# A decoder layer on one core: the layer norms' scaling moved from ScalarE to GpSimd

## The diff under test

The four scalings of each norm are made by GpSimd, right behind its constants, with one `tensor_scalar` (multiply, add) for each 128x128 tile. On TensorE, ScalarE, VectorE and SyncE the other instructions are partly put in another order. GpSimd waits for the scaling of the chunk before, ahead of new constants; the store of the output waits for the store before it. The products and sums of the scan keep their order but for one: product 3 goes ahead of sum 2 and of the third norm. ScalarE's order is also changed in the softplus: its first exponential comes right behind its first half. VectorE makes the third norm's statistics ahead of the expert weights.

```diff
 # GpSimd
 def ln_consts(c, i):
                 pool.wait_ge(ln_step[i], at(c, LN_STEPS, LN_STEPS))
+                pool.wait_ge(ln_out[i], at(c, 4, 0))
                 pool.tensor_tensor(rs, var, eps[:], ALU.add).then_inc(ln_const[i], 1)
...
+            def ln_scale(c, i, dst):
+                pool.wait_ge(ln_const[i], at(c, 4, 4))
+                for t in range(NT):
+                    pool.tensor_scalar(dst[:, t, :], dst[:, t, :], ln_rs[:, i, t:t + 1], ln_shift[:, i, t:t + 1],
+                                       ALU.mult, ALU.add).then_inc(ln_out[i], 1)
...
                 if M is not None:
                     ln_consts(M, 1)
+                    ln_scale(M, 1, x2)
...
                 if A is not None:
                     ln_consts(A, 0)
+                    ln_scale(A, 0, x1)
                 if M is not None:
                     x2t_rest(M)
                 if S is not None:
                     add(S, 1 - p, 1)
+                    product(S, 3)
                     add(S, 1 - p, 2)
                 if O is not None:
                     ln_consts(O, 2)
-                if S is not None:
-                    product(S, 3)
+                    ln_scale(O, 2, acc[:, p])
+                if S is not None:
                     product(S, 4)
 # ScalarE
-            def ln_scale(c, i, dst, t):
-                if t == 0:
-                    act.wait_ge(ln_const[i], at(c, 4, 4))
-                act.activation(dst[:, t, :], dst[:, t, :], ACT.Identity, scale=ln_rs[:, i, t:t + 1],
-                               bias=ln_shift[:, i, t:t + 1]).then_inc(ln_out[i], 1)
...
-                if M is not None:
-                    ln_scale(M, 1, x2, 0)
-                    ln_scale(M, 1, x2, 1)
-                    ln_scale(M, 1, x2, 2)
-                    ln_scale(M, 1, x2, 3)
                 if O is not None:
                     gelu(O, 24)
                     gelu(O, 25)
+                if A is not None:
+                    k_part(A, 0)
                 if M is not None:
                     x2t_copy(M)
-                if A is not None:
-                    k_part(A, 0)
...
                 if F is not None:
                     softplus_part(F, p, 0, 0)
                     softplus_part(F, p, 0, 1)
+                    softplus_exp(F, p, 0)
...
 # VectorE
             def ln_stats(c, i, src, made, made_at):
...
+                if i == 2:
+                    dve.wait_ge(ln_const[i], at(c, 4, 0))
...
                 if O is not None:
                     combine(O, p, 7)
-                if M is not None:
-                    weigh_experts(M, 1 - p)
-                if O is not None:
-                    ln_stats(O, 2, acc[:, p], acc_done, y_count(O, "e7"))
-                if S is not None:
-                    scan_input(S, 1 - p, 5)
+                    ln_stats(O, 2, acc[:, p], acc_done, y_count(O, "e7"))
+                if S is not None:
+                    scan_input(S, 1 - p, 5)
+                if M is not None:
+                    weigh_experts(M, 1 - p)
 # TensorE, one place of about twenty
                 if O is not None:
                     hidden(it, O, 28)
+                    project(O, 6, 0)
                     hidden(it, O, 29)
-                    project(O, 6, 0)
 # SyncE
             def store_out(O, p):
                 sp.wait_ge(ln_out[2], at(O, 4, 4))
+                sp.wait_ge(stored, at(O, 16, 0))
                 sp.dma_start(out[O], acc[:, p]).then_inc(stored, 16)
```

More of the change, by code:

```diff
@@ L335, in iteration @@
                     load_c(S, 1 - p, 5)
+                    load_c(S, 1 - p, 6)
+                    load_c(S, 1 - p, 7)
+                    load_c(S, 1 - p, 8)
                 if A is not None:
@@ L346, in iteration @@
                     load_c(S, 1 - p, 13)
+                    load_c(S, 1 - p, 14)
                     load_xt(S, it, p)
-                    load_c(S, 1 - p, 14)
-                if A is not None:
-                    load_ctx(A)
-                if S is not None:
                     load_c(S, 1 - p, 15)
@@ L354, in iteration @@
                     load_c(F, p, 0)
+                if A is not None:
+                    load_ctx(A)
+                if F is not None:
                     load_c(F, p, 1)
                     load_c(F, p, 2)
+                    load_c(F, p, 3)
                 if O is not None:
                     store_out(O, p)
-                if F is not None:
-                    load_c(F, p, 3)
             for it in range(min(START.values()), CHUNKS + max(START.values())):
@@ L610, in iteration @@
                     hidden(it, O, 30)
-                    hidden(it, O, 31)
+                if A is not None:
+                    out_proj(it, A, p, 0)
+                if O is not None:
                     project(O, 6, 1)
                 if A is not None:
-                    out_proj(it, A, p, 0)
                     out_proj(it, A, p, 1)
@@ L618, in iteration @@
                     project(O, 6, 3)
+                    hidden(it, O, 31)
                 if S is not None:
@@ L625, in iteration @@
                     x_proj(it, F, p, 0)
-                    x_proj(it, F, p, 1)
                 if S is not None:
                     broadcast_b(S, 1 - p, 4)
+                if F is not None:
+                    x_proj(it, F, p, 1)
                 if O is not None:
                     project(O, 7, 0)
-                    project(O, 7, 1)
-                if M is not None:
-                    hidden(it, M, 0)
                 if A is not None:
@@ L636, in iteration @@
                 if O is not None:
+                    project(O, 7, 1)
                     project(O, 7, 2)
-                    project(O, 7, 3)
                 if M is not None:
+                    hidden(it, M, 0)
                     hidden(it, M, 1)
@@ L642, in iteration @@
                     q_proj(it, A, 0)
+                if O is not None:
+                    project(O, 7, 3)
+                if M is not None:
+                    hidden(it, M, 2)
+                    hidden(it, M, 3)
                 if S is not None:
@@ L655, in iteration @@
                     scores(it, A, 0, 1)
+                if F is not None:
+                    dt_proj(it, F, 0)
                 if S is not None:
@@ L659, in iteration @@
                     project(M, 0, 1)
-                if F is not None:
-                    dt_proj(it, F, 0)
                 if A is not None:
@@ L682, in iteration @@
                     probs_transposed(it, A, 0, 0)
+                    probs_transposed(it, A, 0, 1)
                 if S is not None:
                     broadcast_b(S, 1 - p, 8)
-                if A is not None:
-                    probs_transposed(it, A, 0, 1)
                 if M is not None:
@@ L701, in iteration @@
                     hidden(it, M, 11)
+                    project(M, 1, 3)
+                    hidden(it, M, 12)
                 if A is not None:
                     probs_transposed(it, A, 1, 1)
+                if M is not None:
+                    hidden(it, M, 13)
+                    hidden(it, M, 14)
                 if S is not None:
                     broadcast_b(S, 1 - p, 10)
[L706 to L709, removed]
                 if A is not None:
@@ L732, in iteration @@
                 if S is not None:
+                    broadcast_b(S, 1 - p, 11)
                     z_half(it, S, 1 - p, 0)
@@ L739, in iteration @@
                     z_half(it, S, 1 - p, 1)
+                    broadcast_b(S, 1 - p, 12)
                 if A is not None:
@@ L742, in iteration @@
                     values(it, A, 2, 1)
-                if S is not None:
-                    broadcast_b(S, 1 - p, 12)
                 if M is not None:
@@ L750, in iteration @@
                     hidden(it, M, 17)
+                    project(M, 3, 0)
+                    project(M, 3, 1)
+                if S is not None:
+                    broadcast_b(S, 1 - p, 13)
                 if A is not None:
                     probs_transposed(it, A, 3, 1)
[L753 to L760, removed]
                 if X is not None:
                     x_tap(it, X, 1 - p, 0, 3)
+                if M is not None:
+                    hidden(it, M, 18)
+                if X is not None:
                     x_tap(it, X, 1 - p, 0, 2)
-                    x_tap(it, X, 1 - p, 0, 1)
+                if M is not None:
+                    project(M, 3, 2)
+                    hidden(it, M, 19)
                 if S is not None:
                     broadcast_b(S, 1 - p, 14)
-                if M is not None:
-                    project(M, 3, 2)
                 if X is not None:
+                    x_tap(it, X, 1 - p, 0, 1)
                     x_tap(it, X, 1 - p, 0, 0)
@@ L774, in iteration @@
                 if M is not None:
+                    hidden(it, M, 20)
                     project(M, 3, 3)
-                    hidden(it, M, 20)
```

(92 more changed lines are left out.)

7 lines of the change are left out of this document (removed).

## What the kernel has to compute

```python
def _layernorm(x, axis=-1, eps=1e-05):
    m = jnp.mean(x, axis=axis, keepdims=True)
    v = jnp.var(x, axis=axis, keepdims=True)
    return (x - m) / jnp.sqrt(v + eps)
...
x = _layernorm(x + mamba(x))          # 256 inner channels, 16 states, h = dA * h + dBx per token, y = sum over states of h * C
x = _layernorm(x + xattn(x, ctx))     # 16 heads of 8, softmax over 64 keys
x = _layernorm(x + moe(x))            # 8 experts, top 2, 128 -> 512 -> gelu -> 128; all experts are computed and weighted
```

## The kernel as it stood

| | before |
|---|---|
| median of 3 runs | 1769.87 us (1767.46 to 1773.14) |
| profiled execution | 1774.29 us, span 1772.5 us |
| TensorE busy | 1613.0 us (91%) |
| VectorE busy | 1497.4 us (84%) |
| ScalarE busy | 1509.6 us (85%) |
| GpSimd busy | 1345.9 us (76%) |
| chain that ended last | ScalarE 31%, TensorE 30%, VectorE 16%, issue 14%, GpSimd 8% |

### Its profile

The page is one execution under the profiler, slowest core; times in us unless marked ns, Lnnn a source line. Parts: engine busy times, 40 slices in busy tenths (PEclk is TensorE's granted clock), DMA queues, the critical chain, the costliest instruction groups (busy, mean ns, idle before and its releaser), DMA issues.

```text
span 1772.5 us, 32087 instructions
## 1 busy us (share of the span) xinstructions
PE 1613.0 (91%) x11432; PEld 1209.0 (68%) x11432; DVE 1497.4 (84%) x2280; ACT 1509.6 (85%) x2311; POOL 1345.9 (76%) x743
## 2 busy tenths in 40 slices
PE   6347689999999999999999999999999999999997
PEld 2114357777777777777777777777777777777876
DVE  3988999898989999898979999899989999994321
ACT  4555679999999999999989999999999998987652
POOL 0899979797978979796968979697878979793000
PEclk8566889999999999999999999999999999999999
DMA  4111112121211212121112112121112112110000
GB/s 166 46 56 60 54 49 61 43 61 49 63 35 61 61 49 66 44 61 50 61 37 62 60 48 68 37 66 36 58 55 61 60 44 60 49 55 1 7 1 13
DMA packets 47194, 91.88 MB, mean 52 GB/s; under 512 B 5424, under 2 KB 5424, under 8 KB 46768
## 3 DMA queue, kind: packets, MB, share of 16 engines
q1 hardware_dynamic: 47024, 89.66, 16.2%
HBM read 84.92 MB, written 4.72 MB: 51 GB/s over the span
## 4 chain that ended last, share of the span: by engine, by line
ACT 31%; PE 30%; DVE 16%; issue 14%; POOL 8%; ACTq 0%; DVEq 0%; POOLq 0%
PE y_ps L399 10%; ACT hid L838 5%; ACT decay L829 5%; DVE state L1312 5%; DVE in_ps L1305 4%; POOL state L1504 4%; ACT L838 4%; ACT L829 4%; PE a_ps L424 3%; POOL ysum L1513 3%; DVE du L1355 3%; PE h_ps L389 3%; PE a_ps L546 2%; PE h_ps L391 2%; ACT x L844 2%
## 5 line engine op out<-in xcount | busy, mean ns | idle before, releaser
L1504 POOL TENSOR_TENSOR state<-state,c_all 128x1024 f32<-128x1024 f32 x256 | 628.9, 2462 | 188.6 <-DVE state L1312 186.7
L1513 POOL TENSOR_TENSOR ysum<-ysum,state 128x1024 f32<-128x1024 f32 x256 | 615.7, 2405 | 21.7 <-POOL state L1504 0.9
L1312 DVE TENSOR_TENSOR_SCAN state<-decay,in_ps 128x1024 f32<-128x1024 f32 x256 | 584.1, 2282 | 30.6 <-ACT decay L829 10.4
L399 PEld LDWEIGHTS y_ps<-w2s,hid 128*128 128x128 f32 x4096 | 491.2, 192 | 59.6 <-issue 36.6
L399 PE MATMUL y_ps<-w2s,hid 128*128 128x128 f32 x4096 | 515.8, 277 | 8.9 <-DVE acc L1288 8.1
L829 ACT ACTIVATE decay<-dt,par 128x504 f32<-128x504 f32 x512 | 336.4, 705 | 26.4 <-DVE state L1312 25.1
L1305 DVE TENSOR_TENSOR in_ps<-b_ps,du 128x1024 f32<-128x1024 f32 x256 | 313.2, 1224 | 36.7 <-PE b_ps L577 33.7
L838 ACT ACTIVATE hid<-h_ps,par 128x512 f32<-128x512 f32 x256 | 176.9, 691 | 79.1 <-PE h_ps L391 77.6
L577 PE MATMUL b_ps<-bc,select_r 128*128 128x512 f32 x256 | 145.3, 568 | 67.1 <-DVE in_ps L1305 59.4
L838 ACT ACTIVATE hid<-f_ps,par 128x512 f32<-128x512 f32 x256 | 177.0, 691 | 7.0 <-PE f_ps L391 6.2
L1288 DVE SCALAR_TENSOR_TENSOR acc<-y_ps,par,acc 128x128 f32<-128x128 f32 x448 | 124.5, 340 | 63.3 <-PE y_ps L399 63.3
(11 more groups left out here) (130 smaller groups left out, 2644.0 us busy)
## 6 DMA issues: line engine op xcount, KB each, us to landing
c_all<-c_rows SPq DMA_DIRECT2D x256, 256.0 KB, 3.2
xt<-x_t SPq DMA_DIRECT2D x16, 256.0 KB, 3.5
ctxs<-ctx_t SPq DMA_DIRECT2D x16, 256.0 KB, 4.0
xtok<-x_tok SPq DMA_DIRECT2D x16, 256.0 KB, 4.2
out<-acc SPq DMA_DIRECT2D x16, 256.0 KB, 3.4
hid<-w SPq DMA_DIRECT2D x1, 2048.0 KB, 9.8
w2s<-w SPq DMA_DIRECT2D x1, 2048.0 KB, 14.2
par<-params SPq DMA_DIRECT2D x1, 1005.5 KB, 5.0
```

The lines of the kernel that those rows point to most:

```text
L399: mm = pe.matmul(y_ps[:, t * P:(t + 1) * P], hid[:, u % HID_RING, t * P:(t + 1) * P], w2s[:, u * D:(u + 1) * D], start=j == 0, stop=j == H ...
L1312: dve.tensor_tensor_scan(state_of(S, n).rearrange("p h t -> p (h t)"), decay[:, n % DECAY_RING].rearrange("p h t -> p (h t)"), in_ps[:].re ...
L1504: pool.tensor_tensor(h, h, c_all[:, n % C_RING, :].unsqueeze(1).to_broadcast([P, HALVES, TOK]), ALU.mult).then_inc(prod_done, 1)
L1513: pool.tensor_tensor(ysum[:, q], ysum[:, q], state_of(S, n), ALU.add).then_inc(add_done, 1)
```

## Forecast, written ahead of the run

It took ScalarE as the tightest engine, 97.33 of 102.7 us per iteration. Of 4.8 us freed, 1.9 us would reach the period over 16 iterations, 30 us: 1770 - 30 = 1740 us, range 1708 to 1770.

## On the chip

Run time went up by 2.5%.

The changed kernel takes 1814.01 us (median of 5 runs, 1811.21 to 1815.77) against 1769.87 us for the kernel before (median of 5 runs, 1766.43 to 1773.14): the ratio is 1.0246, with a 95% interval of 1.0227 to 1.0266. It is slower by 44 us, where 1740 us was forecast.

A forecast was written before the change was run, and what follows sets the result against it.

The forecast's parts named there:

- one gain, 1.9 us per iteration from ScalarE's freed time: Loop period: less than half of ScalarE's freed 4.8 us arrives, 1.9 us over 16 iterations, 30 us in all.
- ScalarE is the tightest engine.: Ten middle iterations: ScalarE, busy 97.33 of 102.7 us, taken as tightest; TensorE's 99.84 us set aside as holding overlap.
- Each scaling takes about 0.4 us off ScalarE, 4.8 us per iteration.: ScalarE: twelve 128x128 scalings leave, each freeing about 0.4 us, together 4.8 us; ScalarE then needs 92.5 us per iteration.
- A 128x128 pass on GpSimd takes 0.4 to 0.5 us.: GpSimd: estimated from its larger passes; twelve scalings add 5.4 us per iteration, bringing GpSimd to 92 us.
- It falls where GpSimd idles, and x1 and x2 come sooner.: GpSimd: scalings fill idle 7.63 us before one product, 4.23 us before third norm's constants; x1, x2 skip the ScalarE handover.
- The way to the other side: GpSimd: scaling costs 1 us, GpSimd reaches 99 us, scans delayed 1.5 us per iteration, 1794 us; slower by over 0.3%: 0.12.

## Afterwards

### Why the prediction was wrong

**What cost the time.** On VectorE the change moves two additions of the softplus past a neighbour each: the second went from ahead of the scan of state 13 to behind it, directly ahead of the two products du = dt * xc. All three passes read both inputs from SBUF, and such a pass, when it meets a running GpSimd instruction, lasts until about 0.5 us past that instruction's end. In every chunk but the first, one of the two products met a GpSimd instruction at its start before (2.85 us) and the other one at its end (0.66 us); after, both took 2.85 us. With the additions put back where they were, and nothing else, the changed kernel took 1766.25 instead of 1814.01 us. With only the additions moved, the kernel before took 1831.83 instead of about 1768 us. With one input of the products in PSUM, the changed kernel took 1750.63 and the kernel before 1749.81 us, and the distance of 44 us was gone. The products went from 52.7 to 85.6 us in all, and TensorE waited 53.8 instead of 17.4 us for the attention tile behind them. After one such gap, of 3.49 us, its granted clock averaged 0.66 over the next 4.7 us; at the same place before, behind a gap of 0.86 us, it was 1.00.

**The step that failed.** The prediction adds up the time from one gain, 1.9 us per iteration from ScalarE's freed time, and has no term for VectorE's new order, of which it names only the third norm's statistics. That order was put at nothing and cost 47.8 us, by the run with the additions put back. The gain, forecast at 30 us, did not come either: with the additions back in place all the rest of the change brought 4 us (1766.25 against 1770.13 us).

The Trainium skill's page "SBUF — State Buffer", section "Who interferes with whom", says that a VectorE instruction with two SBUF inputs contends with a GpSimd instruction that reads SBUF, and that only one of the two can hold the ports that they share. By that rule, the trace agrees on VectorE's side: 0.68 us alone, 2.85 us under a 2.7 us GpSimd instruction, and 677 ns for the same product once one input came from PSUM.

The Trainium skill's page "TensorE: Matmul & The Clock Gate", Part 1, says that the engine falls to half rate after it has idled; the trace agrees, with a mean of 0.66 behind the gap of 3.49 us.

**"ScalarE is the tightest engine."** This was wrong too. TensorE was busy for 97.2% of the ten middle windows and ScalarE for 94.8%, and the prediction set TensorE's figure aside as overlap. (It also took an iteration as 102.7 us, the length of a window; it is 99.6 us. The shares are not touched by that.) ScalarE lost 65.5 us of work and nothing was gained. With the products' input in PSUM, the changed kernel is as fast as the one before (1750.63 and 1749.81 us), though ScalarE is busy 1443.5 us in the first and 1508.0 in the second. With the additions back in place, ScalarE waits 113.0 us for first layers of the experts from TensorE, against 83.8 in the kernel before: freed time became waiting. What limits these kernels at 1750 to 1770 us was not isolated. TensorE is busy 1604 to 1613 us in all four of them (the kernel before, both with the products' input in PSUM, and the changed one with the additions back), and has 46% of the last chain in the last of these.

**"Each scaling takes about 0.4 us off ScalarE, 4.8 us per iteration."** Nearly: 65.5 us over 16 chunks are 4.1 us each, 0.34 us per scaling.

**"A 128x128 pass on GpSimd takes 0.4 to 0.5 us."** Right: 0.45 us, four in 1.75 us, 5.25 us per chunk; 5.4 were estimated.

**"It falls where GpSimd idles, and x1 and x2 come sooner."** Only in part. With every other instruction in its old order, the move of the scalings alone took 1786.25 us, 18 us more than the kernel before. ScalarE waited 43.8 us for the transposed x1 there, though how much of the 18 us that wait makes is not shown. With the new orders, but the additions in their old place, 1766.25 us were measured.

**The way to the other side.** It was named as a GpSimd scaling of 1 us that delays the scans. The scaling is half that, and the scans waited 17.9 us in all for GpSimd's sums after the change, 5.2 before. The direction that was held possible came by another mechanism, and the 1814 us lie beyond both the range and that figure of 1794.

### What to carry to other kernels

Where GpSimd runs without gaps, price each VectorE operation with two SBUF inputs by where it stands. Here the same product took 0.66 us when the GpSimd instruction beside it had 0.1 us left, and 2.85 us when it had 2.3 us left; of the two products in a row, the second waited in every chunk but the first, and with an addition directly ahead both did. One such operation moved past a scan can outweigh the change it came with, so in a diff that reorders a whole kernel look first for instructions whose duration depends on their neighbours. What counts is who waits behind them: in the run with the additions put back, other passes of VectorE stayed 19 us longer than before and the kernel was no slower, while the two products in a row stand ahead of a tile that TensorE needs. And before taking work off an engine that is 95% busy, compare it with the others: here TensorE was 97% busy, and taking 4.1 us per chunk from ScalarE gave nothing.

### What the runs showed of the hardware

The wait is unequal: VectorE's product grew from 0.68 to 2.85 us, while the GpSimd instructions beside it took 2.63 to 2.69 us, where one that met no such pass took 2.38. And the gaps on TensorE came with more than their own length: with the additions put back, TensorE's waits for the attention tile fell by 33.5 us, and its busy time for the same matmuls by another 17.8 us, while its mean granted clock rose from 0.941 to 0.954.
